# Idle bf16 products behind the last TensorE work of nine stages in a four-layer kernel

## What was changed

A helper `idle_pe(e, n, bank)` issues n products of constants: 128 bf16 columns of `colr` as stationary operand, 384 bf16 columns of it as moving operand, into 384 columns of a PSUM bank that nothing reads there. The form is that of `heat_pe`. It is called behind the last product of

- every norm over features: 6 products into bank 7 (six executions: LN1, LN2, LNA, LNB, LNC, LN3),
- the recurrence: 10 products into bank 0,
- the folding: 5 products into bank 2,
- the gate: 8 products into bank 0.

That makes nine stage ends and 59 products. They wait for no semaphore and signal none; they stand ahead of PE's drain, which waits for them. Nothing else changes.

```diff
+        def idle_pe(e, n, bank):
+            for _ in range(n):
+                mm(e, PS[:, bank, 0:384], K("colr", 0, 64).bitcast(BF16), K("colr", 0, 192).bitcast(BF16))
...
         def ln_pe(e, q):
...
                         p = mm(e, PS[:, 2 + t % 2, j:j + 1], TMP[:, t % 3, 128 * j:128 * j + 128], K("mean", 0, 1))
                     p.then_inc(ln_cols, 1)
+            idle_pe(e, 6, 7)
...
             rescale_pe(e, NC)
             update_pe(e, NC)
+            idle_pe(e, 10, 0)
...
             mo_pe(e)
+            idle_pe(e, 5, 2)
             barrier(e, st.up())
...
             gate_pe(e)
+            idle_pe(e, 8, 0)
             barrier(e, st.up())
```

## The computation

```
xn = layernorm(x)
x  = x + attention_i(xn) + feedforward_i(xn)
```

## Baseline

| | us |
|---|---|
| runs of the kernel before: median, lowest, highest (3 runs) | 2175.63, 2169.21, 2182.12 |
| the profiled execution, its own device time | 2169.05 |
| its span, first to last instruction | 2167.2 |
| PE busy in it | 1850.6 (85%) |
| mean granted TensorE clock | 0.878 |

### Profiler output for the unedited kernel

How to read it: one execution, slowest core, us unless ns; L and a number is a source line. 1 busy time by engine, 2 the same in 40 slices (tenths; PEclk the granted TensorE clock), 3 DMA queues, 4 the chain that set the end, 5 groups by cost and what they waited for, 6 DMA issues and landing times.

```text
span 2167.2 us, 36000 instructions
## 1 busy us (share of the span) xinstructions
PE 1850.6 (85%) x12384; PEld 1219.6 (56%) x12384; DVE 1315.7 (61%) x4959; ACT 976.3 (45%) x2490; POOL 318.3 (15%) x455
## 2 busy tenths in 40 slices
PE   6888677888887999999998888997899864999888
PEld 5455455655665577875556667543544541963333
DVE  3687899999898445774333667251311432469886
ACT  2422566666665232334443223553453213537666
POOL 0000000000000002310000002004044034307642
PEclk9999799999897677999999558997999967989989
DMA  3001200000000000000001100021023102625662
GB/s 116 1 13 27 44 20 26 26 20 26 26 20 12 31 1 2 3 2 0 1 1 78 42 0 1 1 88 36 6 20 59 78 20 58 92 65 97 101 105 42
DMA packets 93284, 76.13 MB, mean 35 GB/s; under 512 B 22320, under 2 KB 85168, under 8 KB 92336
## 3 DMA queue, kind: packets, MB, share of 16 engines
q1 hardware_dynamic: 85424, 65.31, 13.1%
q0 software_dynamic: 7680, 8.53, 2.2%
HBM read 48.86 MB, written 23.51 MB: 33 GB/s over the span
## 4 chain that ended last, share of the span: by engine, by line
PE 56%; DVE 20%; ACT 10%; issue 4%; DMA 3%; SPq 2%; another core or an unknown queue 2%; POOL 2%; PEld 0%; DVEq 0%; PEldq 0%; ACTq 0%; POOLq 0%
PE ps L204 52%; ACT sm L213 6%; DVE big L217 3%; DVE sm L225 3%; PE ps L208 2%; DMA d_pt<-big 2%; PE ps L2503 2%; ACT big L213 2%; DVE big L231 1%; ACT big L212 1%; DVE tmp L221 1%; SPq L2590 1%; SPq L877 1%; DVE sm L221 1%
## 5 line engine op out<-in xcount | busy, mean ns | idle before, releaser
L213 ACT ACTIVATE tmp<-ps,bi 128x512 f32<-128x512 f32 (+1 forms) x226 | 153.7, 683 | 196.3 <-PE ps L204 178.7
L213 ACT ACTIVATE sm<-sm 128x1 f32<-128x1 f32 x513 | 174.6, 340 | 141.3 <-DVE sm L225 88.5
L204 PE MATMUL ps<-big,mw 128*128 128x512 f32 (+3 forms) x476 | 217.1, 554 | 10.1 <-DVEq L252 5.6
L204 PE MATMUL ps<-big,co 128*128 128x256 f32 (+1 forms) x360 | 151.1, 540 | 65.3 <-ACT big L213 44.6
L213 ACT ACTIVATE big<-ps 128x512 f32<-128x512 f32 (+1 forms) x296 | 151.0, 558 | 74.2 <-PE ps L204 71.7
L231 DVE TENSOR_REDUCE big<-ps 128x2 f32<-128x512 f32 x256 | 160.4, 673 | 16.4 <-PE ps L204 15.8
L204 PEld LDWEIGHTS ps<-ke,big 32*128 32x128 f32 (+2 forms) x1632 | 136.1, 196 | 52.3 <-ACT big L212 33.4
L204 PE MATMUL ps<-ke,big 32*128 32x128 f32 (+2 forms) x1632 | 150.5, 293 | 9.5 <-ACT big L212 1.8
L204 PE MATMUL ps<-ke 48*128 48x256 bf16 (+4 forms) x638 | 130.1, 319 | 31.3 <-DVE big L217 16.9
L217 POOL TENSOR_TENSOR big<-big,co 128x512 f32<-128x512 f32 x32 | 40.1, 1274 | 690.8 <-ACT big L212 690.8
L204 PE MATMUL ps<-tmp,mw 128*128 128x512 f32 x288 | 140.3, 599 | 0.7 <-ACT tmp L212 0.7
(11 more groups left out here) (256 smaller groups left out, 3769.8 us busy)
## 6 DMA issues: line engine op xcount, KB each, us to landing
mw<-d_tab SPq DMA_DIRECT2D x32, 328.0 KB, 3.5
mw<-m SPq DMA_DIRECT2D x2, 4096.0 KB, 12.7
d_pt<-big SPq DMA_DIRECT2D x32, 192.0 KB
ke<-d_pt SPq DMA_DIRECT2D x72, 64.0 KB
big<-d_pt SPq DMA_DIRECT2D x72, 64.0 KB
mw<-d_pt SPq DMA_DIRECT2D x48, 64.0 KB
d_xs<-big SPq DMA_DIRECT2D x1, 2560.0 KB, 16.6
big<-d_xs SPq DMA_DIRECT2D x5, 512.0 KB, 7.0
```

Source lines behind the costliest of these rows:

```text
L204: return e.matmul(out, lhsT, rhs, start=start, stop=stop)
L213: return e.activation(out, in_, f, bias=0.0 if bias is None else bias, scale=scale, **kw)
```

## Expected

PE, busy 85% of the span at a clock switching between two levels, was taken as the bound. Delays of +1.5 +0.2 +0.6 and gains of -5.0 -2.0 -0.8 -1.4 -1.4 -0.8 gave -9.1: 2175.6 to 2166.5 us, range 2156 to 2178.

## On the chip

Faster: a run takes 0.61% less time than it did.

| | us |
|---|---|
| before: median, lowest, highest (12 runs) | 2175.99, 2169.21, 2182.12 |
| changed: median, lowest, highest (12 runs) | 2162.99, 2155.33, 2171.52 |
| ratio of the changed kernel to the one before | 0.9939, 95% interval 0.9918 to 0.9961 |
| predicted | 2166.5, range 2156 to 2178 |

The change makes the kernel 0.6% faster, 13.0 us by the medians. A second measurement beside other kernels gave 0.9943 (0.9913 to 0.9974). All ratios are taken over the runs within 1.5% of the fastest run of the same kernel; only e4_ahead has runs outside that, two of its twelve. The time lies inside the range, 3.5 us under the forecast, and the interval reaches to either side of the 0.5% that was called the edge of what can be told.

A forecast was written before the change was run, and what follows sets the result against it.

The forecast's parts named there:

- A product's price: Back to back, one idle product adds 0.16 us of PE work at 2.4 GHz or 0.32 at 1.2 GHz.
- The recurrence's end: Ten products against a cover of 2.2 us delay the barrier by +0.6 us, bounds 0 and +1.0.
- The folding: Clock rises there, turns fall from 2.37 to about 1.55 us: -5.0 us, at most -6.8, other bound 0.
- The second rival: Folding falls back to the low clock: it gives 1.5 us, LN1 nothing; -2.8 us in all, 2173 us; chance 0.12.
- LN1: Norm behind the folding starts at 2.4 GHz: -2.0 us, from 27.3 instead of 30.0; its own end costs +0.5.
- The yardstick of the norms: Norms at 1.2 GHz in their first part lose about 2 to 3.5 us; LN2, slow only at its end, nothing.
- The norms' ends: Six products delay LN1, LN2, LN3 by +1.5 us together (+0.6 to +3.6), LNA, LNB, LNC by +0.2 (0 to +1.2).
- LNB: Norm behind the gate: idle gap shortens from 4.40 to 3.1 us, clock falls a little later: -0.8, bounds 0 and 3.6.
- `xt`: Transposing stage, run twice, starts at a higher clock: -0.4 us each, at most 1.1 each.
- The feed-forward behind LNB: Its first 5.0 us at 1.2 GHz speed up: -1.4 us, bound 2.5, as PE must wait for ACT's first results.
- The likeliest case: The forecast itself: a gain of 4 to 11 us, 2163 to 2172 us, chance 0.48.
- the case in which all holds: Rival: folding, LN1, LNB, feed-forward, experts and `xt` all gain fully: -18.8 us, 2157 us; chance 0.28 (all hold or nearly).

The follow-up runs named there:

- e4_ahead: Changed kernel with products moved ahead of the waits where the clock falls, 24 behind the gate, 14 ahead of the recurrence's last rescale, six behind its last update: ratio 0.9913.
- e1_fold_only: Changed kernel without the products of norms and gate; ten behind the recurrence and five behind the folding remain: ratio to before 0.998.
- e3_scan_only: Changed kernel with only the ten products behind the recurrence, none at norms, gate or folding: ratio to before 0.9951.
- e6_scan_three: Changed kernel with only three products behind the recurrence in place of ten, none elsewhere: 2177.7 us in one run.
- e5_filled: Changed kernel with four products in each norm's first two and last two waits, four or eight behind its last product, 24 behind the gate: 2152.28 us, ratio 0.9892.
- e7_change_again: The changed kernel itself, timed once more beside other kernels: ratio to before 0.9943.
- e8_change_look: The changed kernel itself, profiled once more in one run: 2164.5 us.
- e9_gate_eight: e5_filled with eight products behind the gate instead of 24: ratio to before 0.9908.

## Review

### Why the prediction held, step by step

- *A product's price*: right. Ten in 3.38 us at a clock of 0.51, eight in 1.47, five in 0.99, six in 2.13, 1.82 or 1.14.
- *The recurrence's end*, +0.6: with the 2.33 us of the earlier trace rows behind the last update (698.0) the folding would begin at 700.3; it begins at 701.37, so +1.06, just past the upper bound of +1.0.
- *The folding*, -5.0, bound -6.8: -6.64. The turn was forecast at about 1.55 us and measured at 1.54. The term was small by 1.6 because I allowed a slow opening; the clock had risen before the first transpose. The second rival, in which the folding falls back, did not come in any of the eight profiles. The Trainium skill says (TensorE: Matmul & The Clock Gate, Part 4: PE-mode transpose) that full clock does not engage for transposes. The folding is no test of that: only 8 of its 56 MATMUL instructions are transposes, and the clock stood at 1.00 before the first of them; what speaks against the rule stays the `xt` of the earlier trace rows, where the clock stood at 1.00 from 1732.6 us on after transposes alone.
- *LN1*, -2.0 and +0.5 for its end: -2.7 together, of which the end is +0.87. How much of it the change brings is not settled. LN1 with no products of its own took 26.64 and 26.70 us behind a raised folding (e1_fold_only, e3_scan_only), and behind a folding at 0.50 it took 30.00 (before) and 27.71 (e6_scan_three): the start at 2.4 GHz is worth 1.0 to 3.4 us by these.
- *The yardstick of the norms* was off. I read that LN2 loses nothing by the 3.8 us at 1.2 GHz at its end, since it took as long as LNC. But LNC has the shift as a last step and LN2 has not; with a clock of 1.00 (e5_filled) LN2 took 26.41 us and LNC 27.22, so LN2 did lose 0.9.
- *The norms' ends*: mis-sized. I took +1.5 for LN1, LN2 and LN3 and +0.2 for the other three together; PE's drains came 2.26 and 1.09 us late there. I had hoped that the products would raise the clock at some ends. They come behind the fall, and at five of six ends they ran at 1.2 GHz (at LN1's in part). e5_filled, where products stand ahead of the fall and PE ends no norm, shows that the place was the fault.
- *LNB*, -0.8: -0.43. The size is near, the reason held in one profile of three. In the first the clock fell 0.9 us into LNB, behind the gap, as forecast. In e7_change_again and e8_change_look LNB's first four products took 1.98 us behind the same gap, the clock stood at 1.00 for the first 5.4 us and fell in the norm's own first waits. *Experts*, -1.4: -1.53. *`xt`*, -0.8: -1.12 in sum.
- *The feed-forward behind LNB*, -1.4: the term that failed. Its first six passes took 3.38 us instead of 5.30, yet the stage stayed at 71.8 us, and with a clock of 1.00 from its first product (e5_filled) it took 71.4. In all twelve profiles it took 70.6 to 73.2. In both traces PE waits later for ACT, the longest time 5.3 us before and 4.8 after. ACT itself stands idle there for up to 8.4 us before and 7.8 after, in a stretch in which POOL issues indirect DMAs; the profile names no engine that releases it. A start that is 2 us earlier is lost there. What holds ACT up was not tried, so that cause stays open.

By the stages in the first table and the +1.06 the sum is -8.0 us against the forecast -9.1; the medians gave -13.0 and, in the second measurement, -9.3. The 5 us between the first two stand in none of these stages. The likeliest case was the right one, with the folding nearly at the bound of the case in which all holds. That the sum came so near is in part luck: folding and LN1 gave 2.8 us more than forecast, and the feed-forward, the recurrence's end and the other norms 4.4 less.

The reason for the range, that a clock fall hits other stretches in each run, held in part. LN2 repeats to 0.01 us in four kernels that leave it as it was, but LNC, left as it was in the same four, took 27.23 to 30.27, and in three profiles of the changed kernel 27.21 to 30.40, with the fall at other points. The last stage is a second source that the forecast did not have: 21 us over the twelve profiles, though only 3.6 over the three of the changed kernel. Which of the two makes the spread of the timed runs the profiles do not show.

### What to carry to other kernels

An idle product pays where it raises the clock before a stage whose pace PE sets; the folding gave 6.6 us for ten products that held up its barrier by 1.1, and three gave nothing. Inside a stage, put them into the waits in which the clock would fall. Behind the last real product they may meet a clock that has fallen, take twice as long, and hold up the barrier; they still pay there where the next stage gains more, as at the recurrence's end and ahead of the experts (1.7 us). Work out their cover at the clock that the place really has. And before one profile's stage length is called a gain, see how it repeats.

### What the runs showed that I had not expected

- The last stage wanders by 21 us over twelve profiles of nearly the same program, more than the whole change. What SyncE's queue waited for there, in total, times and longest, in the profiles of before, the changed kernel and e9_gate_eight (in this order, with a last stage of 238.4, 244.6 and 227.2 us):

```profile
SPq L2590 <- DMA d_pt<-big: 44.8, 11, 6.6
```

```profile
SPq L2596 <- DMA d_pt<-big: 50.1, 11, 6.1
```

```profile
SPq L2600 <- DMA d_pt<-big: 4.3, 3, 2.0
```

The shortest last stage is the one whose stores into `d_pt` were hardly waited for. The other eleven follow it: where this wait came to 39 to 48 us the stage took 234.6 to 240.2, where it came to 49 to 52 it took 244.6 to 248.5. Whether the wait is the cause was not tried, and why the stores were early in that run stays open.

- A few more products don't always help: behind updates at 1.2 GHz ten products raised the clock in eight profiles of eight; behind updates that were themselves at 2.4 GHz and so half as long, six did not hold it (e4_ahead). Whether the number or the place decides was not tried.
- A gap of 3.1 us in PE's work behind dense products did not by itself cost the clock: behind it LNB started at 1.00 in two of three profiles of the changed kernel, and fell back later in the norm's first waits. In e9_gate_eight, where two groups of four products stand in those waits, it did not fall.
